# GNN layer on one core: where the zero fills of the scatter table stand in the DMA queue

**Trace summary.** One profiled execution on the slowest core, in us unless ns is written; L12 is line 12 of the kernel. 1 busy time (PEld: TensorE's weight loads), 2 busy tenths in 40 slices (PEclk: granted clock), 3 DMA queues, 4 the chain that ended last, 5 costly groups with the idle time before them and its releaser, 6 DMA issues.

```text
span 981.6 us, 15079 instructions
## 1 busy us (share of the span) xinstructions
PE 886.1 (90%) x4878; PEld 736.2 (75%) x4878; DVE 650.6 (66%) x1702; ACT 569.1 (58%) x1269; POOL 414.3 (42%) x438
## 2 busy tenths in 40 slices
PE   3999999999999999999999999999606879999993
PEld 2887788778778877888888888888605667787872
DVE  3456565565666556567877777767405987888986
ACT  3354345435434543544856767567215995998987
POOL 5753363454445336300466566566660001233322
PEclk9999999999999999999999999999857999999997
DMA  6959898799679669633488778776558975998996
GB/s 173 243 157 318 260 280 246 236 266 289 164 210 273 166 183 277 202 112 103 100 198 193 185 206 206 176 185 115 59 75 340 413 315 160 365 351 300 346 321 234
DMA packets 166052, 220.90 MB, mean 225 GB/s; under 512 B 63716, under 2 KB 128498, under 8 KB 165994
## 3 DMA queue, kind: packets, MB, share of 16 engines
q1 hardware_dynamic: 137128, 157.54, 50.5%
q0 software_dynamic: 23488, 38.42, 20.0%
q10 hardware_dynamic: 5378, 24.29, 6.0%
HBM read 130.43 MB, written 89.78 MB: 224 GB/s over the span
## 4 chain that ended last, share of the span: by engine, by line
PE 48%; DMA 19%; POOL 12%; DVE 11%; issue 6%; ACT 3%; SPq 0%; POOLq 0%; ACTq 0%; DVEq 0%
PE bank L893 23%; POOL node_table L466 11%; DMA node_table<-sums,cur 10%; PE bank L1242 8%; PE bank L901 7%; DMA rest<-node_table 5%; PE bank L875 4%; DVE unread_eq L684 4%; DMA rest<-in_x 3%; PE bank L1253 2%; DVE x L704 1%; DVE g_lo L666 1%; PE bank L1249 1%; PE bank L1215 1%; DVE g_hi L663 1%
## 5 line engine op out<-in xcount | busy, mean ns | idle before, releaser
L425 POOL DMA_INDIRECT land<-in_x,cur x196 | 193.7, 988 | 58.9 <-issue 52.1
L466 POOL DMA_INDIRECT node_table<-sums,cur x98 | 160.1, 1634 | 102.3 <-DMA node_table<-sums,cur 60.6
L653 DVE TENSOR_TENSOR x_lo<-bank,x_hi 128x512 fp32r<-128x512 f32 (+1 forms) x102 | 68.0, 668 | 90.1 <-ACT x L491 49.4
L893 PE MATMUL bank<-x_hi,w1m_hi 128*128 128x512 f32 (+1 forms) x300 | 122.6, 409 | 0.0
L893 PE MATMUL bank<-x_hi,w1h_hi 128*128 128x512 f32 (+1 forms) x300 | 121.4, 405 | 0.7 <-DVE x_lo L653 0.7
L487 ACT ACTIVATE x_hi<-bank 128x512 fp32r<-128x512 f32 (+1 forms) x102 | 59.3, 584 | 103.8 <-PE bank L875 103.8
L893 PE MATMUL bank<-x_lo,w1h_hi 128*128 128x512 f32 (+1 forms) x300 | 117.1, 390 | 0.0
L893 PE MATMUL bank<-x_hi,w1h_lo 128*128 128x512 f32 (+1 forms) x300 | 117.1, 390 | 0.0
L893 PE MATMUL bank<-x_hi,w1m_lo 128*128 128x512 f32 (+1 forms) x300 | 116.6, 389 | 0.0
L893 PE MATMUL bank<-x_lo,w1m_hi 128*128 128x512 f32 (+1 forms) x300 | 115.9, 386 | 0.0
L1242 PE MATMUL bank<-work,rest 128*128 128x128 f32 x680 | 88.0, 287 | 6.9 <-DMA rest<-in_x 3.9
(11 more groups left out here) (194 smaller groups left out, 2144.1 us busy)
## 6 DMA issues: line engine op xcount, KB each, us to landing
node_table<-zero SPq DMA_DIRECT2D x25, 1024.0 KB, 10.7
rest<-node_table SPq DMA_DIRECT2D x34, 640.0 KB, 11.3
rest<-in_x SPq DMA_DIRECT2D x32, 640.0 KB, 6.8
out_rows<-rest ACTq DMA_DIRECT2D x30, 640.0 KB
x_turned<-x SPq DMA_DIRECT2D x22, 768.0 KB, 4.2
x<-x_turned SPq DMA_DIRECT2D x22, 768.0 KB, 4.3
land<-in_edge_attr SPq DMA_DIRECT2D x96, 128.0 KB, 6.1
drow<-in_dst SPq DMA_DIRECT2D x48, 256.0 KB, 5.7
```

The source lines that it names most:

```text
L425: pool.indirect_dma_start(out=land[0:r, slot, kind, t, :], out_offset=None, in_=x, in_offset=bass.IndirectOffsetOnAxis(ap=cur[0:r, slot, k ...
L466: pool.indirect_dma_start(out=table, out_offset=bass.IndirectOffsetOnAxis(ap=cur2[0:r, g % 2, t:t + 1], axis=0), in_=sums[0:r, g % 2, t, : ...
L653: dve.tensor_tensor(x_hl[1][:, k, 0:n], bank[:, TURN + k % 2, 0:n], x_hl[0][:, k, 0:n].bitcast(F32), ALU.subtract).then_inc(lo_ready, 1)
L893: last = pe.matmul(bank[:, first + c, 0:n], w[wi][:, k, c * P:(c + 1) * P], x_hl[vi][:, k, 0:n], start=(k == 0 and j == 0), stop=(k == KC ...
```

**Starting point.**

- time, median of 3 runs: 986.71 us (982.86 to 987.76)
- time of the profiled execution: 983.37 us
- span of the profile: 981.6 us
- TensorE matmul / weight load busy: 886.1 us (90%) / 736.2 us (75%)
- VectorE / ScalarE / GpSimd busy: 650.6 (66%) / 569.1 (58%) / 414.3 us (42%)
- chain that ended last, by engine: PE 48%; DMA 19%; POOL 12%; DVE 11%; issue 6%; ACT 3%
- fills of the table: 25 of 1024 KB, 10.7 us median from issue to landing
- first and last issue of a fill: 29.2 and 413.2 us
- reads of the stored features: 22 of 768 KB, 4.3 us median

**Task.**

```python
feat = concatenate([x[dst], x[src], edge_attr], axis=1)
h = silu(feat @ w_full1.T + b_full1) @ w_full2.T + b_full2
score = sigmoid(_bn(h, gamma_int, beta_int))
m = silu(feat @ w_n1.T + b_n1) @ w_n2.T + b_n2
out = segment_sum(score * m, dst, num_segments=N)
y = relu(x + _bn(out, gamma_bn, beta_bn))
result = _layernorm(x + y, axis=-1)
```

**Patch.** Before, each of the twelve pairs had two fills ahead of its other transfers, and one stood behind the loop. Now pairs 0 to 4 have none; pairs 5 to 11 have two each, fills 0 to 13; and fills 14 to 24, eleven of them, stand behind the loop, ahead of the reads of stage two. The number and size of the fills are the same.

```diff
--- before.py
+++ after.py
@@ -333,8 +333,9 @@
             sp.wait_ge(c_zero, 1)
 
             for p in range(NP):
-                zeros(2 * p)
-                zeros(2 * p + 1)
+                if p >= OUT:
+                    zeros(2 * (p - OUT))
+                    zeros(2 * (p - OUT) + 1)
                 if p < NP - 1:
 
                     sp.wait_ge(e_turned, e_turned_to(at(p, 0), KC - 1))
@@ -360,7 +361,8 @@
                     sp.wait_ge(counted, at(p, 0))
                     dst_row(group(p + 1, 0), at(p + 1, 0) % TG, drow_in)
                     dst_row(group(p + 1, 1), at(p + 1, 1) % TG, drow_in)
-            zeros(G)
+            for i in range(2 * U, G + 1):
+                zeros(i)
 
 
             def features(r, half):
```

**Outcome.** Slower: a run takes 0.78% more time than it did.

| | before | after |
|---|---|---|
| time, median (lowest to highest), 8 runs each | 985.56 us (982.86 to 987.76) | 992.75 us (989.04 to 999.74) |
| ratio, 95% interval | | 1.0078 (1.0043 to 1.0113) |
| profiled execution, time / span | 983.37 / 981.6 us | 989.26 / 987.5 us |
| a fill, issue to landing, median | 10.7 us | 10.3 us |
| ScalarE waits for the first read of x_turned | 0 us | 11.9 us |

The account below looks back on a forecast made before the run. The prediction took TensorE to bound stage one's edge groups: 0 us gained there, 0 to 2 us lost to the late first read, likeliest 1.3. So 986.71 plus 1.3 gave 988 us, range 983 to 995 us.

Parts of the forecast that it names:

- nothing to gain in stage one: Stage one's edge groups: TensorE bounds them with or without queue load, so taking ten fills out of five pairs gains 0 us.
- the path and its slack: End of stage one: fills delay the first x_turned read; landing by 454 us costs nothing, any excess goes into the end whole.
- the price of a fill: Burst behind stage one: 2.9 to 3.16 us per 1.05 MB fill, read landing at 453 to 456 us, cost 0 to 2 us.
- The named danger: End of stage one: fills alone drain slower, 4 us each; read lands at 464 us, some 10 us late, time 997 us.
- the load of the fills on the DMA engines: After stage one: fills' load on HBM and DMA engines costs; with the read first, still +7 us, 993 us; no chance given.
- the fills land too late for the first scatter: First scatter: late fills delay it; with the read first, still +7 us, 993 us; the prediction said no scatter waits.
- each moved fill costs its share: Fills moved behind the loop: each costs its share of 7.2 us; six of ten left would cost +4.3 us; no chance given.
- one disturbance of fixed size: End of stage one: a single disturbance, say the clock falling while TensorE waited; all 25 behind stays near 995 us; no chance given.

**Why the prediction missed the cost but held the time.**

**The cause.** The kernel after is slower by 7.2 us (992.75 against 985.56) because thirteen zero fills, instead of three, now stand in SyncE's queue at the end of stage one, ahead of the first read of the stored features. That read landed at 463.0 us, where ScalarE had been ready for it at 451.25 us in the kernel before; ScalarE waited 11.9 us, and the h statistics and the first sums behind it came 8.0 us later. With the read issued ahead of the same eleven fills the kernel took 986.41 us; with seven fills behind the loop 984.91, as before (985.01 in the 23 runs of the kernel before made beside these); with all 25 there 1034.83.

**Right: nothing to gain in stage one.** The prediction took TensorE as the limit there with or without the load on the queues. Taking the fills out of the first five pairs lowered the DMA share of a pair from 0.88 to 0.71, and TensorE stayed at 34.43 of 34.70 us.

**Right: the path and its slack.** It held that the fills delay the first read, that ScalarE can bear a landing by 454 us, and that what is over goes whole into statistics, scores and scatters. The landing was 9.0 us over; the h statistics came 8.0 us later, since the two h results, 1.3 us apart on a busy TensorE before, ran back to back once their sums had been waiting. From there nothing was given back: the table was read 8.7 us later, and the scatter chain itself varies by a microsecond or two (with seven fills behind the loop the first sums came at the same time as before, and the table was still read 0.9 us later).

**Wrong: the price of a fill.** The step was that a fill takes 2.9 to 3.16 us, so that the read lands at 453 to 456 us and the cost is 0 to 2 us. A fill took 3.69 us: 1.05 MB at the 284 GB/s at which the fills ran once their burst had lasted 8 to 10 us, and 44.0 us for twelve further fills when all 25 stood behind the loop. The ten fills that the change put there were thus 37 us instead of 29 to 32. Some 1.5 us more came from the starting point: the first read of the kernel before had landed at 424.9 us and not at 424, and the fills began 0.6 us later after the change. The read landed 7 to 10 us later than forecast, and as the slack had been used up by the forecast already, the whole error went into the time: 1.3 us forecast, 7.2 measured.

The trace of the kernel before had no row with the lower rate. Its window of 364 GB/s also counted gathers (131 GB/s) and the receivers' rows, which are rows of `dst` (11), beside 222 for the fills. But with fills alone, from 416 to 422 us, it had moved 347 GB/s, 3.0 us a fill. So the price was right for the start of a burst, and wrong for what followed: with thirteen fills the rate was 347 to 348 GB/s until about 425 us and 280 to 285 from 428 to 456 us. The issue time of 3.16 us was the mean of 0.5, 4.9 and 4.0 us, the first fill going into a queue that still had room; after the change the last fills took 3.6 us each to issue. Why the rate falls is open. The Trainium skill, in "DMA: Bandwidth & Descriptors", section "Where 436 GB/s comes from", gives about 358 GB/s as the share of HBM bandwidth of a core; an estimate from that page would be 2.9 us a fill, the same miss, and the measured 284 GB/s decides for a long burst.

**The named danger was the case.** The prediction's way to the other side was fills at 4 us each, the read in at 464 us and 997 us in all; it was 3.7 us and 463 us. The prediction gave slower by over 0.5% a chance of 0.24 and within 0.5% one of 0.68; the measured 0.78% was the less likely of the two. That the range of 983 to 995 us held the median is owed to its wide upper side and not to the price of a fill, and three of the eight runs were near its upper end or over it (994.42, 997.05 and 999.74). Why the kernel after spreads over 10.7 us where the kernel before spreads over 4.9 in eight runs, and over 7.1 in another 23, is open: no trace was taken of a long run.

**The rival causes.** That the load of the fills on the DMA engines was the cost falls with the read put first: same fills, same 283 GB/s, and ScalarE on time at 451.11 us. That the fills land too late for the first scatter falls too: after the change the last one landed at 460.3 us, and the first scatter was issued at 483.7. That each moved fill costs its share falls with seven behind the loop, where six of the ten moved fills cost nothing. That it was one disturbance of fixed size falls with all 25 behind: 3.7 us for every further fill, in the one run made of that kernel.

**What to carry to other kernels.**

Before bulk transfers are gathered into a burst, list what stands behind them in the same issuing program and give each its time of need: the burst costs nothing up to the slack of the first, and its full length beyond that. Price the burst by the rate of a burst of that length. A short one can mislead, even where it has the queue to itself: three fills showed 347 GB/s, thirteen settled at 284. A window in which others share the queue and issue times into a queue that isn't full yet mislead as well. Where the slack is of the size of the burst, an error of 20% in the rate is the whole result. Load taken off a queue that nobody waits for is worth nothing, and moving one read ahead of the burst passes a smaller wait on to the next transfer in line (1.4 us by the medians, here).

**What the runs showed of the hardware.**

- Fills of 1 MB in packets of 512 bytes, SBUF to HBM, with nothing else moving, ran at 345 to 349 GB/s (DMA share 1.15) for the first 8 to 10 us of a burst and then at 280 to 288 GB/s in every window of 4 us (share 0.93 to 0.96) to its end, in each of four kernels: with 9, 13 and 25 fills in a row, and with one read among thirteen. The kernel before, with three in a row, showed only the first rate, 347 GB/s. What makes it fall is open.
- A read of 768 KB took 9.9 us from issue to landing behind thirteen fills, though it was issued only once SyncE had got all of them out; the shortest landing of the 22 reads of that kernel was 3.9 us. Towards the end of the burst the queue took a new fill every 3.6 us, the rate at which it drained. The Trainium skill, in "DMA: Bandwidth & Descriptors", section "Queues, rings and completion order", says that descriptors on each DMA engine are consumed in the order of the ring; the trace agrees, as the last fill landed at 460.3 us and the read at 463.0.
- TensorE's clock fell when it ran out of work: 0.85 of full speed in 460 to 464 us and 0.50, the lower of its two levels (1.2 GHz), in 464 to 468 us, where it waited 4.69 us for the h results, until 465.47 us. Matmuls of 128x512 took 0.63 us instead of 0.39 there:

```profile
460.40 0.39 PE L895 MATMUL bank<-x_hi,w1m_lo 128*128 128x512 f32 x1
465.47 0.76 PE L903 MATMUL bank<-gm_hi,w2m_hi 128*128 128x512 f32 x1 [4.69 <-ACT units L531]
466.04 0.63 PE L903 MATMUL bank<-gm_lo,w2m_hi 128*128 128x512 f32 x1
...
469.79 0.40 PE L903 MATMUL bank<-gm_lo,w2m_hi 128*128 128x512 f32 x1
```

It cost the end nothing that the trace shows: from the last h statistics to the first rounded message it was 11.44 us before (457.38 to 468.82) and 11.44 us after (465.36 to 476.80), and the chain of that stretch runs through VectorE and ScalarE.
